# Rows of maxima sent through GpSimd's software queue, with a new table of shifts for the order of work

## The chip, the cores and the metric

The kernel runs on the 8 NeuronCores of one Trainium2 chip. Each core works on one of 8 batch elements and the cores never talk to each other. A core has five engines, each with an instruction queue of its own that is worked off in order: PE (TensorE, matrix products; PEld is its load of weights, which overlaps), DVE (VectorE), ACT (ScalarE), POOL (GpSimd) and SP (SyncE, which here only issues transfers, DMAs). The metric is the device time in us of the slowest core; lower is better.

## The reference, cut to what matters

Six blocks in a row, each `x = x + block(layernorm(x))`, on x of 512 rows by 256 columns per core:

```python
x = x + attn(ln(x), causal, rotary positions)          # attention 0, 16 heads of 16
x = x + xattn(ctx, ln(x))                              # attention 1, keys and values from ctx
x = x + ffn(ln(x), 768 hidden, silu gate, int weights) # gated
x = x + attn(ln(x), causal, linear position bias)      # attention 2
x = x + xattn(ln(x), ctx, ctx, group_prob, mask)       # attention 3, weights times group_prob
x = x + ffn(ln(x), 1024 hidden, gelu, ternary weights) # ternary
# each attention, per head:
att = softmax(q @ k.T * 16 ** -0.5 + bias_and_mask)    # (attention 3: att = att * group_prob)
y = att @ v
```

Softmax needs the largest score of every row ahead of the exponential. The kernel finds it in a first product of queries and keys, and feeds it as three more rows of the operand into a second product, whose result is then already reduced by the maximum.

## The kernel before, in words

**Tiling.** The work is cut into 12 units n: block n // 2, half n % 2 of the 512 rows. An attention unit has 4 groups g of 4 heads. For a group the program does, in this order: `search` (PE, keys by queries into a bank of PSUM, L1241, L1244), `max` (DVE, L1008, or L1005 in attention 3), `neg` (DVE, the negated maxima split into three bf16 parts, L1022 to L1029), `turn_neg` (PE, transposes them, L1251), `take_neg` (ACT, copies them to `mrows`, L836), `max_rows` (a DMA from `mrows` to the three top rows of `qs`, 6 KB, 32 times in all), and then for each key tile `scores` (PE, L1268, with mask products L1271, L1273), `exp` (ACT, L846, to `probs`) and `values` (PE, L1303 to L1306, into `acc`). In attention 3 the probabilities are first multiplied by group_prob: half of the heads on DVE (`weigh_v`), half on POOL (`weigh_p`, L780). `scores` of a group wait for its `max_rows`.

**Queries and keys.** After `project` (PE, L1208) and `take` (ACT, L807) the float32 values are split into three bf16 parts: `cast1`, `cast2` (ACT, L828), `part1`, `part2` (DVE for q, L975; POOL for k, L752, L757). `stack` sends each part by 3, 2 and 1 DMAs of 128 KB into the rows of `qs` or `ks` (six per unit and operand). `cast1` of the next unit waits until the stacks of the one before have landed, since the buffer `parts` is shared. `slopes` is a small DMA of position rows into `qs`. `search` waits for slopes and for all stacks of its unit.

**What sets the order.** `Plan` (from L160) lists every step with engine, cost and dependences, and schedules them once, when the program is built: on the engine that is free next it takes, of the steps that can start within `PATIENCE`, the one of the highest rank, reduced by `EAGER` times its start. A rank is the longest path to the end plus a shift from the table `HURRY`, by stage and unit. The lists in `order` then are the engines' programs. The planner's costs set the order and nothing else.

**Queues.** In the kernel before, SP issues everything but `load_gated` (L713 to L715) and `load_mask` (L720, L721), which POOL issues. SP's transfers go through the hardware queue q1, POOL's through the software queue q0. `max_rows` stands in SP's list among the stacks, and SP waits there for `take_neg`.

Of the kernel before, what the change touches and what calls it, by code (L numbers as in the profile page):

```python
# [31 lines left out]
HG = H // G  # L32
# [17 lines left out]
R_MAX = R_POS + 2  # L50
K_SEARCH, K_ALL = R_MAX, R_MAX + 3
# [17 lines left out]
def half_of(n):  # L69
    return n % 2  # L70
# [90 lines left out]
class Plan:  # L161
# [5 lines left out]
    PATIENCE = {"act": 100, "dve": 150, "pool": 50, "pe": 0, "sp": 150}  # L167
    EAGER = 2.0
# [5 lines left out]
    HURRY = {**{("other", n): v for n, v in {0: -200, 3: -2300, 5: -292400, 6: -47600, 7: -300, 8: 37900, 9: 28600, 10: -29700, 11: 2800}.items()},  # L174
              **{("front", n): v for n, v in {0: 28500, 2: 739800, 3: 1300, 4: -32500, 5: 216900, 6: -2200, 7: 26000, 8: 379400, 9: 8800, 11: -400}.items()},
              **{("merge", n): v for n, v in {0: 143600, 2: -1000, 3: 1300, 4: -1100, 6: 596200, 7: 278200, 8: -900, 9: -36100}.items()},
              **{("q", n): v for n, v in {0: 6300, 1: -3000, 2: 107000, 3: 400, 6: 130300, 7: -77200, 8: 124100, 9: 190600}.items()},
              **{("k", n): v for n, v in {0: 4600, 1: -46900, 2: 800, 3: 168700, 7: 403600, 8: 43200, 9: 1400}.items()},
              **{("v", n): v for n, v in {0: 58400, 1: 6100, 2: 171100, 3: -1300, 6: 1900, 7: 3100, 8: -611200, 9: 3400}.items()},
              **{("search", n): v for n, v in {0: 160100, 1: -900, 2: -78600, 7: 115800, 8: 5200, 9: -1300}.items()},  # L180
              **{("weights", n): v for n, v in {0: -500, 1: -529900, 2: 600, 6: -3100, 7: -2900, 8: -3300, 9: -1900}.items()}}
# [71 lines left out]
    def attention(self, n, act, dve, pool):  # L253
# [33 lines left out]
        for g in range(G):  # L287
# [14 lines left out]
            op(("max_rows", n, g), "sp", 800, [("take_neg", n, g)], work=20)  # L302
# [71 lines left out]
    def schedule(self):  # L374
# [74 lines left out]
        for e, names in self.order.items():  # L449
            for name in names:  # L450
                kind = f"{name[0]}_{e}"
                if e == "sp" or name[0].startswith("load"):
                    kind = "_".join(map(str, (name[0], *name[1:2])))
                    if name[0] == "max_rows":
                        kind = f"max_rows{GROUP_NO[name[1:]] % 4}"
                    if name[0] == "stack":
                        kind = f"stack_{name[2]}{name[3]}"
                    if name[0] == "store":
                        kind = "store"
                self.kind[name] = kind  # L460
                self.nth[name] = count.get(kind, 0)
                count[kind] = count.get(kind, 0) + 1
# [6 lines left out]
class Decoder:  # L469
# [88 lines left out]
    def ended(self, *op):  # L558

        transfer = self.plan.engine[op] == "sp" or op[0].startswith("load")  # L560
        return self.sem[self.plan.kind[op]], (self.plan.nth[op] + 1) * (16 * self.transfers(op) if transfer else 1)
# [58 lines left out]
    def sync_program(self, sp):  # L620
        d = self.dram
        for op in self.plan.order["sp"]:
# [3 lines left out]
            def move(dst, src):  # L626
                sp.dma_start(dst, src).then_inc(done, 16)  # L627
# [55 lines left out]
            elif kind == "max_rows":  # L683
                g = op[2]
                if self.unmet(sp, "take_neg", n, g):
                    sp.wait_ge(*self.ended("take_neg", n, g))
                move(self.qs[R_MAX:K_ALL, half_of(n), HG * g:HG * g + HG, :], self.mrows[:, GROUP_NO[n, g] % 4, :])
# [13 lines left out]
    def pool_program(self, pool):  # L701
# [3 lines left out]
        for op in self.plan.order["pool"]:  # L705
# [47 lines left out]
            elif kind == "part2":  # L753
# [3 lines left out]
                nc.gpsimd.tensor_tensor(self.parts[x][:, 2], self.f32[x][:], self.parts[x][:, 1], ALU.subtract).then_inc(done, 1)  # L757
            elif kind == "vinit":
# [696 lines left out]
```

## Time and profile before

| | us |
|---|---|
| median of 3 runs | 408.86 (408.18 to 409.71) |
| profiled execution, its own time | 405.27 |
| span of its slowest core (core 1) | 403.5 |
| spans of the 8 cores | 399.3 to 403.5 |
| busy in that span: PE, DVE, ACT, POOL | 338.0, 293.7, 226.3, 97.7 |

The span runs from the first to the last instruction of a core; 1.8 us of the execution lie around it. A busy PE is a PE with a matmul in its pipeline, at whatever clock was granted. In the span the stages follow each other about so: start and attention 0 to 102 us, attention 1 to 175, gated block to 222, attention 2 to 290, attention 3 to 372, ternary block to the end; neighbours overlap by some units' work.

### The profile page before, as it was taken

How to read it: one execution, taken by the hardware profiler on the slowest of the kernel's cores; microseconds unless marked ns; L12 is line 12 of the kernel's file. 1: busy time of each engine (PE TensorE's matmuls, PEld its weight loads, DVE VectorE, ACT ScalarE, POOL GpSimd, SP SyncE). 2: the span in 40 equal slices, each digit the busy share in tenths (PEclk: the TensorE clock that was granted, in tenths of full speed). 3: DMA queues.
4: the chain of work that ended last, by engine and by line, in shares of the span. 5: the costliest groups of instructions: out<-in, count | busy, mean ns of one | idle time of the engine just before them, and what ended most of it. 6: DMA issues, size and time to landing. Idle time of an engine off the chain costs nothing.

```text
span 403.5 us, 7612 instructions; the slowest of 8 cores (399.3 to 403.5 us)
## 1 busy us (share of the span) xinstructions
PE 338.0 (84%) x2786; PEld 207.2 (51%) x2786; DVE 293.7 (73%) x702; ACT 226.3 (56%) x494; POOL 97.7 (24%) x94
## 2 busy tenths in 40 slices
PE   1941798799998999989995899899999889888573
PEld 0731655365454434468884664555555434444343
DVE  3583936574798797342343899999989999986695
ACT  1231153566556868654330383477989779974443
POOL 1462130230020000102422200200263655567000
PEclk9995889899999999999999999999999999999859
DMA  6469999776024100346799573060004100000001
GB/s 164 109 88 143 156 145 205 84 105 81 4 93 95 27 3 2 94 102 98 81 119 205 111 84 34 2 81 1 5 2 62 19 2 4 1 2 0 2 0 52
DMA packets 33384, 26.90 MB, mean 67 GB/s; under 512 B 3882, under 2 KB 31786, under 8 KB 33322
## 3 DMA queue, kind: packets, MB, share of 16 engines
q1 hardware_dynamic: 30964, 23.81, 37.1%
q0 software_dynamic: 2384, 2.62, 4.1%
q8 instruction: 22, 0.36, 0.4%
q14 instruction: 14, 0.11, 0.1%
HBM read 14.95 MB, written 0.52 MB: 38 GB/s over the span
## 4 chain that ended last, share of the span: by engine, by line
PE 49%; DVE 20%; DMA 14%; issue 5%; ACT 5%; SPq 3%; POOL 3%; POOLq 0%; ACTq 0%; DVEq 0%
PE e L1268 9%; PE bank L1241 8%; PE acc L1306 7%; DMA ks<-parts_k 6%; DVE mx L1008 5%; DVE bank L1005 4%; PE bank L1208 4%; PE bank L1324 3%; SPq L627 3%; PE acc L1304 3%; PE bank L1337 2%; DMA qs<-in_slopes 2%; DMA qs<-mrows 2%; ACT probs L846 2%; DMA ident<-in_ident 2%
## 5 line engine op out<-in xcount | busy, mean ns | idle before, releaser
L846 ACT ACTIVATE probs<-e 128x512 f32<-128x512 f32 x224 | 117.8, 565 | 40.0 <-PE e L1268 19.6
L1008 DVE TENSOR_REDUCE mx<-bank 128x1 f32<-128x512 f32 (+3 forms) x152 | 91.1, 655 | 18.7 <-PE bank L1244 14.4
L1268 PE MATMUL e<-qs,ks 101*128 101x256 bf16 x448 | 88.6, 267 | 7.4 <-ACT probs L846 5.4
L1241 PE MATMUL bank<-ks,qs 98*128 98x512 bf16 (+3 forms) x256 | 73.9, 354 | 21.8 <-DMA qs<-in_slopes 13.9
L1268 PEld LDWEIGHTS e<-qs,ks 101*128 101x128 bf16 x448 | 39.6, 98 | 45.9 <-ACT probs L846 22.6
L780 POOL TENSOR_TENSOR wprobs<-probs,gT 128x512 f32<-128x512 f32 x32 | 46.6, 1466 | 59.7 <-ACT probs L846 31.1
L1241 PEld LDWEIGHTS bank<-ks,qs 98*128 98x128 bf16 x256 | 25.4, 102 | 49.1 <-issue 25.2
L1306 PE MATMUL acc<-probs,v 128*32 128x256 f32 (+1 forms) x640 | 48.5, 374 | 0.7 <-ACT probs L846 0.7
L1005 DVE CUSTOM_DVE_ANT_0 bank<-bank,mneg 128x512 f32<-128x512 f32 x64 | 42.7, 715 | 1.6 <-PE bank L1241 1.3
L730 POOL TENSOR_SCALAR veps<-mv 128x2 f32<-128x2 f32 x12 | 2.6, 217 | 140.5 <-DVE mv L939 140.5
L856 ACT ACTIVATE bank<-bank,mx 128x512 f32<-128x512 f32 x48 | 31.3, 655 | 0.5 <-DVE mx L1005 0.4
L1273 PE MATMUL e<-maskT,mats 128*128 128x256 bf16 x128 | 30.9, 273 | 0.0
L780 DVE TENSOR_TENSOR wprobs<-probs,gT 128x512 f32<-128x512 f32 x32 | 25.4, 811 | 3.8 <-PE acc L1304 1.8
L1244 PE MATMUL bank<-mats 128*128 128x128 bf16 x128 | 26.9, 239 | 0.0
L1208 PE MATMUL bank<-xnT,weights 128*128 128x256 f32 x96 | 25.3, 416 | 1.8 <-ACT xnT L794 1.8
L836 ACT ACTIVATE mrows<-bank 12x256 bf16<-12x256 bf16 x32 | 11.7, 365 | 19.4 <-PE bank L1251 19.2
L1208 PEld LDWEIGHTS bank<-xnT,weights 128*128 128x128 f32 x96 | 19.4, 209 | 5.8 <-issue 1.3
L1271 PE MATMUL e<-mats 128*128 128x128 bf16 x128 | 22.0, 220 | 0.0
L1304 PE MATMUL acc<-wprobs,v 128*32 128x256 f32 x256 | 20.4, 388 | 1.4 <-DVE wprobs L780 1.2
L1306 PEld LDWEIGHTS acc<-probs,v 128*32 128x32 f32 x640 | 12.8, 108 | 16.2 <-issue 12.9
L828 ACT ACTIVATE parts_k<-f_k 128x512 bf16<-128x512 f32 x16 | 10.1, 630 | 18.6 <-DMA ks<-parts_k 13.2
L752 POOL TENSOR_TENSOR f_k<-f_k,parts_k 128x512 f32<-128x512 f32 x8 | 9.3, 1164 | 43.2 <-ACT parts_k L828 43.2
(124 smaller groups left out, 524.1 us busy)
## 6 DMA issues: line engine op xcount, KB each, us to landing
qs<-parts_q SPq DMA_DIRECT2D x48, 128.0 KB, 4.5
ks<-parts_k SPq DMA_DIRECT2D x48, 128.0 KB, 6.0
weights<-in_w_attn SPq DMA_DIRECT2D x8, 512.0 KB, 5.7
ffn_area<-in_w SPq DMA_DIRECT2D x2, 1024.0 KB, 8.0
bias_row<-in_b_attn SPq DMA_DIRECT2D x4, 256.0 KB, 7.3
gT<-in_gT SPq DMA_DIRECT2D x1, 1024.0 KB, 6.5
ffn_area<-in_w_down POOLq DMA_DIRECT2D x1, 768.0 KB, 13.6
x<-in_x SPq DMA_DIRECT2D x2, 256.0 KB, 5.7
```

What stands on the lines that cost most here:

```text
L780: ops.tensor_tensor(self.wprobs[:, u % 2, heads, :], self.probs[:, u % PROBS, heads, :], self.gT[:, kt:kt + 1, self.columns(n)].broadcast_ ...
L846: nc.scalar.activation(self.probs[:, u % PROBS, 2 * i:2 * i + 2, q0:], self.e[(2 * u + i) % E_BANKS][:, :, q0:], ACT.Exp, scale=ISCALE).th ...
L856: nc.scalar.activation(bank[:], bank[:], ACT.Exp, bias=least, scale=-1.0, accum_out=self.total[:, half_of(n), g, qt, h:h + 1]).then_inc(do ...
L1005: ins = nc.vector.tensor_tensor_reduce(bank[:], bank[:], self.mneg[:, TH * half_of(n) + qt, :], -ISCALE, HIGHEST, ALU.add, ALU.min, out)
L1008: ins = nc.vector.tensor_reduce(out, bank[:, 0:keys * len(heads)].rearrange("p (h c) -> p h c", c=keys), AX.X, ALU.max)
L1208: ins = mm(bank[:, o * HALF:(o + 1) * HALF], self.weights[:, slot, m, f, o * P:(o + 1) * P], src[:, f, :], start=f == 0, stop=f == F - 1)
L1241: ins = mm(out, self.qs[0:K_SEARCH, half_of(n), h, qt * P:(qt + 1) * P], self.ks[0:K_SEARCH, attention_of(n) % 2, h, 0:keys], start=True, ...
L1244: ins = mm(out[:, keys - P:], self.diag, self.tri_qk, start=False, stop=True)
L1268: ins = mm(out[:, q0:], self.ks[0:K_ALL, attention_of(n) % 2, h, kt * P:(kt + 1) * P], self.qs[0:K_ALL, half_of(n), h, q0:], start=True, s ...
L1273: ins = mm(out, self.diag_mask, self.maskT[:, kt, self.columns(n)], start=False, stop=True)
L1304: ins = mm(out, vh, self.wprobs[:, u % 2, hh, :], start=first and not summed, stop=last, tile_position=at)
L1306: ins = mm(out, vh, self.probs[:, u % PROBS, hh, q0:], start=first, stop=last, tile_position=at)
```

## The change

`max_rows` is planned on POOL (cost 1000, landing 1250 later, by the planner's figures) and POOL's program now waits for `take_neg` and issues the transfer, with the same source, destination and size. SP's program loses it. Beside that, `PATIENCE`, `EAGER` and the table `HURRY` get other numbers, so that the order of steps changes on all engines. No step is added or removed.

```diff
-    PATIENCE = {"act": 100, "dve": 150, "pool": 50, "pe": 0, "sp": 150}
-    EAGER = 2.0
+    PATIENCE = {"act": 50, "dve": 150, "pool": 700, "pe": 100, "sp": 400}
+    EAGER = 5.0
...
-              **{("search", n): v for n, v in {0: 160100, 1: -900, 2: -78600, 7: 115800, 8: 5200, 9: -1300}.items()},
+              **{("search", n): v for n, v in {0: -124600, 1: -14600, 2: -13400, 3: 2400, 6: 26700, 7: -3700, 8: 2600, 9: 300}.items()},
...
-            op(("max_rows", n, g), "sp", 800, [("take_neg", n, g)], work=20)
+            op(("max_rows", n, g), "pool", 1000, [("take_neg", n, g)], late=1250)
...
-            elif kind == "max_rows":
-                g = op[2]
-                if self.unmet(sp, "take_neg", n, g):
-                    sp.wait_ge(*self.ended("take_neg", n, g))
-                move(self.qs[R_MAX:K_ALL, half_of(n), HG * g:HG * g + HG, :], self.mrows[:, GROUP_NO[n, g] % 4, :])
...
+            elif kind == "max_rows":
+                g = op[2]
+                if self.unmet(pool, "take_neg", n, g):
+                    pool.wait_ge(*self.ended("take_neg", n, g))
+                pool.dma_start(self.qs[R_MAX:K_ALL, half_of(n), HG * g:HG * g + HG, :], self.mrows[:, GROUP_NO[n, g] % 4, :]).then_inc(done, 16)
```

What the new table does to the order, at three places.

SP at the start, the stacks of unit 0 (`qs<-parts_q`, `ks<-parts_k`), then the slopes rows and the context. Before:

```order
13 L627 DMA ks<-parts_k 16x16x256 x3
14 L627 DMA qs<-parts_q 16x8x512 x2
15 L627 DMA ks<-parts_k 16x16x256 x2
16 L627 DMA qs<-parts_q 16x8x512
17 L627 DMA ks<-parts_k 16x16x256
18 L627 DMA qs<-in_slopes 2x4096
19 L627 DMA ctxT<-in_ctxT 128x2x512
```

After:

```order
12 L627 DMA qs<-in_slopes 2x4096
13 L627 DMA qs<-parts_q 16x8x512 x6
14 L627 DMA ks<-parts_k 16x16x256 x6
15 L627 DMA ctxT<-in_ctxT 128x2x512
```

The slopes go ahead of all stacks, and the six of q ahead of the six of k, where they alternated.

ACT in attention 0, from the first part of unit 2's keys (`parts_k`, `cast1` and `cast2`) to the first part of unit 3's. Before:

```order
18 L828 ACTIVATE parts_k<-f_k 128x512
19 L846 ACTIVATE probs<-e 128x512 x2
20 L866 ACTIVATE o_sum<-acc 128x256
21 L846 ACTIVATE probs<-e 128x2x128 x2
22 L828 ACTIVATE parts_k<-f_k 128x512
23 L807 ACTIVATE f_k<-bank,bias_col 128x256 x2
24 L846 ACTIVATE probs<-e 128x512 x2
25 L866 ACTIVATE o_sum<-acc 128x256
26 L846 ACTIVATE probs<-e 128x2x128 x2
27 L836 ACTIVATE mrows<-bank 12x256
28 L846 ACTIVATE probs<-e 128x512
29 L828 ACTIVATE parts_k<-f_k 128x512
```

After:

```order
31 L828 ACTIVATE parts_k<-f_k 128x512
32 L846 ACTIVATE probs<-e 128x512
33 L874 ACTIVATE oT<-bank 128x512
34 L846 ACTIVATE probs<-e 128x512 x2
35 L828 ACTIVATE parts_k<-f_k 128x512
36 L807 ACTIVATE f_k<-bank,bias_col 128x256 x2
37 L846 ACTIVATE probs<-e 128x512 x3
38 L846 ACTIVATE probs<-e 128x2x128 x2
39 L846 ACTIVATE probs<-e 128x512
40 L836 ACTIVATE mrows<-bank 12x256
41 L828 ACTIVATE parts_k<-f_k 128x512
```

All of it stands later in ACT's list, behind unit 0's last exponentials, and between unit 2's second cast and unit 3's first stand six exponentials of unit 1 where there were five of unit 0.

PE at the end of the gated block (`ffn_area`, the down product of unit 5) and the first search of attention 2 (L1241). Before:

```order
483 L1224 MATMUL bank<-weights,ctxT 128x256 x4
484 L1344 MATMUL bank<-ffn_area 128x256 x12
485 L1241 MATMUL bank<-ks,qs 128x128
486 L1244 MATMUL bank<-mats 128x128
```

After:

```order
474 L1344 MATMUL bank<-ffn_area 128x256 x12
475 L1224 MATMUL bank<-weights,ctxT 128x256 x8
476 L1191 MATMUL bank<-ident,xn 128x128 x4
477 L1208 MATMUL bank<-xnT,weights 128x256 x8
478 L1241 MATMUL bank<-ks,qs 128x128
479 L1244 MATMUL bank<-mats 128x128
```

Two products of the values, the transposes of unit 7 and its two projections now stand between the down product and the search.

On POOL the 32 transfers stand between its other work: four ahead of `load_gated`, two behind it, one behind `load_mask`, and from the second group of attention 3 on seven of them among the 32 products of `weigh_p`. On DVE the steps that quantize the ternary block's weights (`quant_w`, six of them, L1101 to L1105) move from attention 2 (four of them ahead of unit 7's searches) to attention 3, two of them to its last group.

## Rows read from the trace of the kernel before

**Rows 1.** Busy time by stretch: PE, PEld, DVE, ACT, POOL; clock, DMA share, GB/s.

```profile
42.00:62.00 20.00, 17.40 (x139) 11.82 (x138) 12.21 (x33) 7.48 (x19) 5.07 (x6) 0.90 1.03 149
62.00:102.00 40.00, 35.77 (x339) 20.62 (x337) 24.28 (x64) 22.41 (x50) 6.06 (x7) 0.96 0.77 115
222.00:290.00 68.00, 62.96 (x590) 37.69 (x588) 64.05 (x160) 42.03 (x98) 5.43 (x6) 0.99 0.33 47
290.00:372.00 82.00, 74.22 (x670) 40.33 (x668) 72.57 (x176) 67.31 (x167) 48.40 (x37) 1.00 0.08 11
```

**Rows 2.** Timeline of PE: start, us, what; idle time ahead and its releaser.

```profile
54.07 0.27 PE L1268 MATMUL e<-qs,ks 101*128 101x256 bf16 x1
...
72.95 0.23 PE L1268 MATMUL e<-qs,ks 101*128 101x128 bf16 x1 [4.20 <-ACT probs L846]
...
112.97 0.60 PE L1268 MATMUL e<-qs,ks 101*128 101x256 bf16 x4
...
125.79 0.61 PE L1268 MATMUL e<-qs,ks 101*128 101x256 bf16 x4 [1.43 <-DMA qs<-mrows]
...
219.74 0.22 PE L1241 MATMUL bank<-ks,qs 98*128 98x128 bf16 x1 [4.48 <-DMA ks<-parts_k]
...
360.77 0.27 PE L1268 MATMUL e<-qs,ks 101*128 101x256 bf16 x1
```

**Rows 3.** Chain of waits that ended last, two pieces: start, us, what.

```profile
31.29 7.33 DMA qs<-in_slopes
...
118.72 7.02 DMA qs<-mrows
```

**Rows 4.** Timeline of SP's issues: start, us of issuing, transfer.

```profile
25.52 0.57 SPq L627 DMA_DIRECT2D ks<-parts_k  x1
...
30.66 0.58 SPq L627 DMA_DIRECT2D ks<-parts_k  x1
...
46.08 0.83 SPq L627 DMA_DIRECT2D qs<-mrows  x1
...
110.45 0.75 SPq L627 DMA_DIRECT2D qs<-mrows  x1
...
358.54 0.70 SPq L627 DMA_DIRECT2D qs<-mrows  x1
```

**Rows 5.** Timeline of ACT at the start and in attention 0.

```profile
21.99 0.63 ACT L828 ACTIVATE parts_q<-f_q 128x512 bf16<-128x512 f32 x1 [2.48 <-DVE f_q L975]
...
43.57 0.37 ACT L836 ACTIVATE mrows<-bank 12x256 bf16<-12x256 bf16 x1 [2.59 <-PE bank L1251]
...
71.78 0.63 ACT L828 ACTIVATE parts_k<-f_k 128x512 bf16<-128x512 f32 x1 [4.43 <-DMA ks<-parts_k]
```

**Rows 6.** Timeline of DVE at the start.

```profile
22.65 0.98 DVE L975 TENSOR_TENSOR parts_q<-f_q,parts_q 128x512 bf16<-128x512 f32 x1 [0.69 <-ACT parts_q L828]
```

**Rows 7.** Timeline of POOL at the start.

```profile
28.35 1.15 POOL L757 TENSOR_TENSOR parts_k<-f_k,parts_k 128x512 bf16<-128x512 f32 x1
```

**Rows 8.** Stretches of the start, columns as in the first group.

```profile
24.00:26.00 2.00, 0.80 (x4) 0.37 (x2) 1.85 (x5) 1.19 (x3) 0.43 (x1) 1.00 0.00 0
...
28.00:37.00 9.00, 0.00 (x0) 0.00 (x0) 3.61 (x5) 0.84 (x2) 3.11 (x3) 0.54 1.21 115
```

**Rows 9.** Groups by line on POOL: count, busy us, mean ns, idle ahead.

```profile
L780 POOL TENSOR_TENSOR wprobs<-probs,gT 128x512 f32<-128x512 f32 x32 | 46.6, 1466 | 59.7 <-ACT probs L846 31.1 <-PE acc L1304 28.6
...
L713 POOL DMA_DIRECT2D wg<-in_w_gate x1 | 1.0, 951 | 12.9 <-DMA ks<-parts_k 12.9
```

**Rows 10.** The page's DMA issues: count, KB each, median us to landing.

```profile
weights<-in_w_attn SPq DMA_DIRECT2D x8, 512.0 KB, 5.7
...
maskT<-in_maskT POOLq DMA_DIRECT2D x1, 512.0 KB, 5.7
```

**Rows 11.** Groups by line on DVE, the first of three quantizing steps.

```profile
L1101 DVE TENSOR_SCALAR ffn_area<-ffn_area,winv 128x2048 f32<-128x2048 f32 x2 | 2.6, 1280 | 0.0
```

More of the change, by code:

```diff
@@ L173 @@
              **dict.fromkeys(("project_v", "take_v"), "v")}
[L174 to L179, printed above, removed]
-              **{("search", n): v for n, v in {0: 160100, 1: -900, 2: -78600, 7: 115800, 8: 5200, 9: -1300}.items()},
-              **{("weights", n): v for n, v in {0: -500, 1: -529900, 2: 600, 6: -3100, 7: -2900, 8: -3300, 9: -1900}.items()}}
+    HURRY = {**{("other", n): v for n, v in {0: 20100, 1: -166100, 2: 13500, 3: 5000, 4: -6200, 5: -13400, 6: 76900, 7: 31000, 8: -25700, 9: -300, 10: -4600, 11: 22200}.items()},
+              **{("front", n): v for n, v in {0: -10200, 1: 1100, 2: -3300, 3: 5000, 4: -1700, 5: -1100, 6: -2000, 7: -2000, 8: 107500, 9: 25900, 10: -6600, 11: 400}.items()},
+              **{("merge", n): v for n, v in {0: 61300, 1: 67300, 2: -395000, 3: 63400, 5: 34400, 6: -2000, 7: 1700, 8: -1800, 9: -43400}.items()},
+              **{("k", n): v for n, v in {0: -9100, 1: -18000, 2: -15100, 3: 169900, 6: -500, 7: 43000, 8: -1900, 9: -8100}.items()},
+              **{("v", n): v for n, v in {0: 200, 1: -400, 2: -50900, 7: 1400, 8: -41200, 9: -11100}.items()},
+              **{("search", n): v for n, v in {0: -124600, 1: -14600, 2: -13400, 3: 2400, 6: 26700, 7: -3700, 8: 2600, 9: 300}.items()},
+              **{("weights", n): v for n, v in {0: -15800, 1: -663500, 2: -121900, 7: -17000, 8: -400}.items()},
+              **{("q", n): v for n, v in {1: 37700, 2: 1000, 3: 24600, 6: 98100, 7: 11800, 8: 180500, 9: 27200}.items()}}
     TABLE, SWITCH = {"exp": "exp", "total": "exp", "silu": "silu", "gelu": "gelu"}, 1300
@@ L451, in schedule @@
                 kind = f"{name[0]}_{e}"
-                if e == "sp" or name[0].startswith("load"):
+                if e == "sp" or name[0] == "max_rows" or name[0].startswith("load"):
                     kind = "_".join(map(str, (name[0], *name[1:2])))
@@ L558, in ended @@
     def ended(self, *op):
-        transfer = self.plan.engine[op] == "sp" or op[0].startswith("load")
+        transfer = self.plan.engine[op] == "sp" or op[0] == "max_rows" or op[0].startswith("load")
         return self.sem[self.plan.kind[op]], (self.plan.nth[op] + 1) * (16 * self.transfers(op) if transfer else 1)
```

## The prediction, made before the changed kernel ran

> **What bounds the kernel now.** I read the busy time by stretch first [rows 1]. From 42 us on PE is the fullest engine, and what it idles is short: 2.60 us of the 20 up to 62, 4.23 of the 40 up to 102. In attention 2 DVE is as full (64.05 of 68 us), in attention 3 PE, DVE and ACT are all near 70 of 82. So time can be won only where PE or DVE stands still. The timeline of PE shows where that is [rows 2]: 4.20 us ahead of 72.95, 1.43 ahead of 125.79, 4.48 ahead of 219.74. The largest hole is at the start: PE has nothing to do from 25 us [rows 8] until the first search, which waits for the slopes rows, issued at 31.29 and landed 7.33 us later, at 38.62 [rows 3].
>
> **The change part by part.**
>
> *What leaves SP, what comes to POOL.* SP loses 32 issues of about 0.75 us [rows 4], 24 us of issuing, and every wait for take_neg that held later stacks in its list. POOL gains 32. The trace has no small transfer on POOL. Its largest issue there took 0.95 us, for a transfer of 384 KB [rows 9], so 0.75 to 0.95 us each, or 24 to 30 us of an engine that is idle for three quarters of the span. Only attention 3 is different, where POOL is busy 48.40 of 82 us [rows 1]; seven issues there make it 55, no bound.
>
> *The start.* The stacks of q are ready as before: second cast ends at 22.62 [rows 5], second part at 23.63 [rows 6]. In the old list they stood behind the first stack of k, which waited until 25.52 [rows 4], and the 16 DMA engines moved nothing from 24 to 26 [rows 8]. In the new list the three late stacks of q are issued from 22.65 and fill that hole. Nine stacks of 128 KB are left when the first three of q are through, before 24 [rows 8]; at the 115 GB/s of 28 to 37 us [rows 8] one takes 131,072 B / 115 GB/s = 1.14 us, nine take 10.3, so from 24.5 (an estimate: the issue at 22.65 and the time that the queue takes to begin) they move until 34.8, and with 0.5 us of landing 35.3. The last part of k is made at 29.50 [rows 7], early enough. The slopes are long there. The search starts at 35.3 instead of 38.7 (the old end of the wait, 38.62, and a step of 0.1): **−3.3 us**, between −2 and −3.6.
>
> *The first groups.* Their rows of maxima were taken by 43.94 [rows 5], but issued at 46.08 [rows 4] behind stacks of unit 1, into a queue that was full (DMA share 1.03) [rows 1]; the first scores started at 54.07 [rows 2]. PE filled the time with two projections, which now stand later. Issued by POOL the rows need not stand behind SP's backlog. I expect the first scores near 44 and take back most of the 2.60 us that PE idles up to 62 [rows 1]: **−2.0**, between +4 (next but one paragraph) and −4 (with the clock, granted at 0.90 in that stretch).
>
> *The blocked ACT.* At 71.78 ACT starts unit 3's first cast after 4.43 us of waiting for unit 2's stacks [rows 5]; exponentials stood behind it, and PE idled 4.20 us [rows 2]. In the new order more exponentials stand between the two casts, and all of it comes when load_gated's transfers are over. **−3.5**, between 0 and −4.2; I leave 0.7 for a shorter wait.
>
> *The row transfer of 7.02 us* at 118.72 [rows 3] was issued right behind two loads of weights in the same queue and cost PE 1.43 us [rows 2]. In its own queue: **−1.4**, between 0 and −1.4.
>
> *Before attention 2.* PE idled 4.48 us for the last stack of unit 6's keys [rows 2]. Now transposes and projections of unit 7 fill it; the keys come about one gate product later, since one of those moved ahead of their projections. **−3.0**, between 0 and −6 (the stacks of unit 7 come earlier too).
>
> *What the software queue costs.* From issue to use a quiet row transfer on SP took at most 2.5 us: issued at 110.45, used at 112.97, and the last one 358.54 to 360.77 [rows 2, 4]. These are the first and the last of 11 groups where PE came to the scores within 3.5 us of the issue; the other 21 have more air. On POOL I add 0.1 us for issuing, up to half a product of weigh_p (1.47 us [rows 9]) in attention 3, and an unknown difference in landing. The lower bound of that is 0: 512 KB landed in 5.7 us from either queue [rows 10]. The upper bound is 5.7 − 2.0 = 3.7 us, the quickest landing of a POOL transfer there is against a quiet row transfer. I take 0.8 in all, near the lower bound, since equal sizes landed equally. With 0.7 us of air on the mean in the 11 tight groups, spread unevenly, **+3.0**, between 0 and +33.
>
> The Trainium skill, in DMA: Bandwidth & Descriptors, under Specifications, gives the first byte of a GpSimd transfer about 1 us, against 0.6 us from SP. By that the difference in landing would be an estimated 0.4 us, the extra 0.9 with my other two parts, and the sum about the same; no run here shows it.
>
> *Quantizing.* Four steps of 1.28 us [rows 11] move from the gap ahead of unit 7's searches into attention 3, where DVE has 9.4 us of air, two others to its end. **+1.0**, between 0 and +4.
>
> Sum: −3.3 − 2.0 − 3.5 − 1.4 − 3.0 + 3.0 + 1.0 = −9.2 us. The profiled execution took 405.27 us, and lies 3.6 below the median of the runs, 408.86. It would become 396.1, and the median 399.7.
>
> **The rivals.**
>
> *The lead is lost again before 102.* If the full DMA engines hold the rows as long as SP's queue did, then with take_neg at 40.6 (43.94 less 3.3) and 7.2 us of transfer (the 7.02 above is one of that kind) the first scores start at 47.8, and PE, whose searches end by 43.5 without projections to fill in, idles 4.3 us. And unit 3's stacks of k, unit 2's of q and the mask now meet: 12 times 1.14 is 13.7 us, 2.4 more than the time that there is. −9.2 + 4.3 + 2.4 gives −2.5: 406.4 us. For it: DMA share 1.03 there. Against: 512 KB of POOL's landed as fast as 512 KB of SP's [rows 10], so POOL's queue is not the slower one as such.
>
> The Trainium skill (DMA: Bandwidth & Descriptors, Queues, rings and completion order) says that a DMA engine goes round the queues packet by packet; by that rule the rows would pass the backlog and this rival falls. The trace before does not decide it for a small transfer.
>
> *POOL is late with every row: slower.* POOL waits in order. A row stands behind a product of weigh_p, the next product behind the row's wait for take_neg, and PE's values behind that product. With an extra x per row the 11 tight groups cost 11 × (x − 0.7); the gains less quantizing, 12.2 us, are gone at x = 1.8. With x = 2.3 the sum is −12.2 + 17.6 = +5.4: 414 us. For it: 0.75 to 0.95 us of issuing, products of 1.47, and a bound of 3.7 on landing. Against: POOL idles 28.6 us in attention 3 for PE [rows 9], and the new order was made for a later landing.
>
> *DVE holds up POOL's issues.* A quantizing step writes 2048 columns in 1.28 us [rows 11], and in attention 3 some now run when a row is to be issued. If POOL cannot issue meanwhile, four rows lose 1.28 us each, 5 us at most: 402 to 405 us.
>
> The Trainium skill, in SBUF — State Buffer, under "SBUF: two separate sides", says that GpSimd cannot write a transfer's descriptors while DVE runs an operation that takes their shared port. No POOL issue in this trace stands beside such an operation.
>
> *Neither queue matters* and the order is as good as the old one: 408.9 us.
>
> **How the numbers follow.** A measurement of this kernel can tell about 0.5%, 2 us, from no change: same is 406.8 to 410.9. Forecast 0.53 (399.7, own range 394 to 405); lost lead 0.20, half of it under 406.8; slow POOL 0.15; DVE's hold 0.05; no effect 0.07. Faster: 0.53 + 0.10 + 0.05 = 0.68. Same: 0.10 + 0.07 = 0.17. Slower: 0.15. The range goes from 391.5 (all gains near their ends, queue free of cost) to 411, which leaves the slow case out, and little at the low end.
>
> **What would show it.** Search of unit 0 starts near 35.3 us, first scores near 44, and no idle PE of over 2 us up to 102 after that; ACT's cast of unit 3's keys without a wait of 4 us; no PE wait for keys of 4.5 us ahead of attention 2. Rows of maxima on POOL: 0.75 to 0.95 us to issue, used within 3 us in quiet stretches. It is wrong if PE or PEld wait for qs<-mrows for more than 8 us in all, or if weigh_p in attention 3 gets later and PE busy there falls under 72 of 82 us.

## The result, and the profile after

The changed kernel is slower. Beside the kernel before on the same chip its runs were 1.0487 times as long, with a 95% interval of 1.0359 to 1.0615; measured once more among the experiments, 1.0415 (1.0378 to 1.0452), 424.86 us against 408.08. The forecast was 399.7 with a range to 411.0. (The first median, 436.08 us of four runs from 426.0 to 439.27, holds executions in which the cores of a die ran at a lower clock; the ratios leave these out.) The profiled execution took 426.0 us, its slowest core's span 424.2.

Busy time by stretch of the changed kernel, the stretches of [rows 1]:

```profile
42.00:62.00 20.00, 10.13 (x100) 6.61 (x97) 7.22 (x23) 5.14 (x13) 2.47 (x5) 0.74 0.77 112
62.00:102.00 40.00, 34.59 (x276) 22.95 (x278) 27.73 (x66) 19.43 (x43) 13.03 (x16) 0.96 0.83 114
222.00:290.00 68.00, 57.72 (x501) 35.50 (x504) 51.72 (x131) 31.77 (x71) 10.28 (x14) 0.92 0.45 73
290.00:372.00 82.00, 73.53 (x652) 39.15 (x644) 76.79 (x183) 69.02 (x174) 41.77 (x36) 0.98 0.07 12
```

PE is busy 10.13 of the first 20 us, where it was 17.40, and at a lower granted clock, 0.74 instead of 0.90. The timeline of PE says what it waits for; these rows answer to [rows 2]:

```profile
36.75 0.27 PE L1241 MATMUL bank<-ks,qs 98*128 98x128 bf16 x1 [11.98 <-DMA ks<-parts_k]
52.71 0.40 PE L1268 MATMUL e<-qs,ks 101*128 101x256 bf16 x1 [8.58 <-DMA qs<-mrows]
92.66 0.61 PE L1268 MATMUL e<-qs,ks 101*128 101x256 bf16 x2 [5.25 <-ACT probs L846]
240.90 0.40 PE L1268 MATMUL e<-qs,ks 101*128 101x256 bf16 x1 [4.34 <-DMA qs<-mrows]
386.64 1.08 PE L1304 MATMUL acc<-wprobs,v 128*32 128x256 f32 x8 [2.66 <-DVE wprobs L780]
```

The search starts 2.0 us earlier. Then PE stands 8.58 us ahead of the first scores (52.71) and 4.34 ahead of unit 6's (240.90), both times for a row transfer. The chain of waits has these transfers (start, us), which answer to [rows 3]:

```profile
42.24 10.42 DMA qs<-mrows
60.28 1.76 DMA qs<-mrows
232.99 7.87 DMA qs<-mrows
```

The same view of all 32: issuing engine with min, median and max ns of one issue, then who waited, and the time to landing.

```profile
L757 POOL DMA_DIRECT2D qs<-mrows x32: 545/552/765, 42.2 to 373.3; - x32
...
  PEld e L1268: 14.6, 5
  PE e L1268: 12.9, 2
...
DMA to landing us min/median/max: 1.7/1.7/10.4
```

So the software queue is quick where it is quiet, 1.7 us in the median, and slow in the places where the change hoped for it. What SP had issued there, just ahead of 42.24 and 232.99 us:

```profile
35.64 1.80 SPq L627 DMA_DIRECT2D qs<-parts_q  x3
37.49 3.99 SPq L627 DMA_DIRECT2D ks<-parts_k  x6
41.53 0.62 SPq L627 DMA_DIRECT2D weights<-in_w_attn  x1
...
219.12 1.13 SPq L627 DMA_DIRECT2D ffn_area<-in_w  x2
228.30 4.71 SPq L627 DMA_DIRECT2D ks<-parts_k  x6
```

Six stacks of 128 KB and 512 KB of weights in the first place, 2 MB of weights and six stacks in the second. In the first place the row landed at 52.66, just behind the last of the six stacks (52.38) and ahead of the weights (53.89).

### The profile page after: what moved, and what is told of

Same layout as the page of the kernel before. It is cut to its first block, busy times and chain, and to the rows that moved or that the text cites. A ratio compares the mean times of both kernels' runs of the same rounds, so it can differ in the third digit from the quotient of the medians.

```text
span 424.2 us, 7609 instructions; the slowest of 8 cores (415.8 to 424.2 us)
## 1 busy us (share of the span) xinstructions
PE 346.4 (82%) x2786; PEld 209.8 (49%) x2786; DVE 301.5 (71%) x702; ACT 227.7 (54%) x494; POOL 115.6 (27%) x126
## 4 chain that ended last, share of the span: by engine, by line
PE 42%; DVE 19%; DMA 17%; ACT 8%; issue 8%; POOL 3%; SPq 3%; POOLq 0%; ACTq 0%; DVEq 0%
DMA ks<-parts_k 8%; PE e L1268 7%; PE bank L1241 7%; PE acc L1306 6%; PE bank L1208 5%; DMA qs<-mrows 5%; DVE bank L1005 3%; ACT probs L846 3%; DVE mx L1008 3%; PE bank L1324 3%; SPq L627 3%; DMA qs<-parts_q 3%; DVE wprobs L780 2%; ACT bank L856 2%; PE bank L1337 2%
## 5 line engine op out<-in xcount | busy, mean ns | idle before, releaser
L1268 PE MATMUL e<-qs,ks 101*128 101x256 bf16 x448 | 90.5, 274 | 20.0 <-DMA qs<-mrows 12.9
L1241 PE MATMUL bank<-ks,qs 98*128 98x512 bf16 (+3 forms) x256 | 74.8, 358 | 16.5 <-DMA ks<-parts_k 12.1
L1268 PEld LDWEIGHTS e<-qs,ks 101*128 101x128 bf16 x448 | 40.7, 100 | 58.9 <-ACT probs L846 24.9
L757 POOL DMA_DIRECT2D qs<-mrows x32 | 18.4, 575 | 160.1 <-ACT mrows L836 154.5
L1241 PEld LDWEIGHTS bank<-ks,qs 98*128 98x128 bf16 x256 | 25.7, 103 | 45.8 <-issue 19.5
L780 DVE TENSOR_TENSOR wprobs<-probs,gT 128x512 f32<-128x512 f32 x32 | 30.9, 984 | 5.4 <-PE acc L1304 5.3
L1273 PE MATMUL e<-maskT,mats 128*128 128x256 bf16 x128 | 31.9, 280 | 0.0
L1304 PE MATMUL acc<-wprobs,v 128*32 128x256 f32 x256 | 21.8, 412 | 4.0 <-DVE wprobs L780 4.0
L1208 PEld LDWEIGHTS bank<-xnT,weights 128*128 128x128 f32 x96 | 20.5, 221 | 7.6 <-issue 1.9
L1271 PE MATMUL e<-mats 128*128 128x128 bf16 x128 | 23.8, 231 | 0.0
L1306 PEld LDWEIGHTS acc<-probs,v 128*32 128x32 f32 x640 | 12.9, 108 | 15.9 <-issue 12.4
L866 ACT ACTIVATE o_sum<-acc 128x256 f32<-128x256 f32 x32 | 12.2, 383 | 15.7 <-PE acc L1304 8.5
L1324 PE MATMUL bank<-weights,oT 128*128 128x256 f32 x64 | 18.7, 444 | 0.7 <-ACT oT L874 0.7
## 6 DMA issues: line engine op xcount, KB each, us to landing
ffn_area<-in_w SPq DMA_DIRECT2D x2, 1024.0 KB, 12.7
```

What stands on the lines that cost most here:

```text
L780: ops.tensor_tensor(self.wprobs[:, u % 2, heads, :], self.probs[:, u % PROBS, heads, :], self.gT[:, kt:kt + 1, self.columns(n)].broadcast_ ...
L1208: ins = mm(bank[:, o * HALF:(o + 1) * HALF], self.weights[:, slot, m, f, o * P:(o + 1) * P], src[:, f, :], start=f == 0, stop=f == F - 1)
L1241: ins = mm(out, self.qs[0:K_SEARCH, half_of(n), h, qt * P:(qt + 1) * P], self.ks[0:K_SEARCH, attention_of(n) % 2, h, 0:keys], start=True, ...
L1268: ins = mm(out[:, q0:], self.ks[0:K_ALL, attention_of(n) % 2, h, kt * P:(kt + 1) * P], self.qs[0:K_ALL, half_of(n), h, q0:], start=True, s ...
L1273: ins = mm(out, self.diag_mask, self.maskT[:, kt, self.columns(n)], start=False, stop=True)
L1306: ins = mm(out, vh, self.probs[:, u % PROBS, hh, q0:], start=first, stop=last, tile_position=at)
```

## Experiments

In the diffs `ahead(plan, engine, first, names)` is a helper that moves the steps `names` in an engine's finished list to the place directly ahead of `first`; everything else keeps its order. Ratios are against the kernel before on the same chip.

**The change once more**, unchanged:

> The changed kernel once more beside the kernel before, so that the experiments stand against a narrower interval: 424 to 432 us.

424.86 us, as told above.

**Queue and order apart.** The two halves of the change, each alone: the old order with the rows moved into POOL's list, and the new order with the rows moved into SP's, each at the time at which the planner has take_neg end.

```diff
+        for name in [x for x in self.deps if x[0] == "max_rows"]:
+            self.order[self.engine[name]].remove(name)
+            to, at = self.order["pool"], self.done["take_neg", *name[1:]]    # "sp" in the other kernel
+            to.insert(next((i for i, y in enumerate(to) if self.start[y] > at), len(to)), name)
```

> Order of the kernel before on PE, DVE, ACT and SP, to the instruction; only the 32 transfers of the rows of maxima go through GpSimd's software queue. Theory A (a row waits in the DMA engines for whatever was issued before it, in any queue, and the new order left PE without work meanwhile): the rows of the first groups, issued near 44.3 us, land near 52 to 54 as they did from SP, the later quiet ones in 1.7 us; PE has its old fill-in work, so 405 to 412 us. Theory B (the software queue as such costs the loss, the new order is good for some 12 us): 420 us or more, with first scores later than 54 us.

> Order of the changed kernel on PE, DVE, ACT, to the instruction; the 32 transfers of the rows go through SP's hardware queue as before the change. Theory A: PE still stands at the first scores of units 0 and 6 for 5 to 9 us, and 420 to 432 us stay. Theory B: with the software queue gone the order shows its worth, 397 to 405 us.

Queue alone: 411.75 us, 1.0085 (1.0041 to 1.0128). Order alone: 425.64 us, 1.0444 (1.0381 to 1.0507), as long as the whole change. The loss is the order's. The queue costs 3.5 us in the old order and nothing that shows in the new one.

More than half of that lies in attention 3: from unit 8's first scores to those of unit 9's last group the traces have 76.7 us with the queue and 74.4 before. Unit 8's groups start at the same distances in both, to 0.02 us; the loss comes in unit 9. There a product of `weigh_p` stands behind a row in POOL's list and waits with it for `take_neg`. With the queue, and before:

```profile
338.75 0.58 POOL L757 DMA_DIRECT2D qs<-mrows  x1 [2.35 <-ACT mrows L836]
339.36 4.20 POOL L780 TENSOR_TENSOR wprobs<-probs,gT 128x512 f32<-128x512 f32 x3
```

```profile
334.80 4.75 POOL L780 TENSOR_TENSOR wprobs<-probs,gT 128x512 f32<-128x512 f32 x3 [2.11 <-PE acc L1304]
```

Counted from unit 8's first scores (290.04 and 286.35) the product starts 0.9 us later, and the first scores of unit 9's third group come 1.4 us later. The last group adds 0.9: its row took 2.78 us to land, where the other seven of these two units took 1.6 to 2.2, and PE waited 0.70 for it. Seven of the eight rows of units 8 and 9 were issued 0.3 us after their take_neg; the one that was 1.3 late delayed nothing.

**Three queues for the same row.** The new order with the rows issued by ACT, in a hardware queue of its own, right behind take_neg; and the same with the old order.

```diff
+            to = self.order["act"]
+            to.insert(to.index(("take_neg", *name[1:])) + 1, name)
```

> The changed kernel, but each row transfer is issued by ACT in its own hardware queue, right behind take_neg. Theory A: the rows of groups 0 and 1 still land at 51 to 53 us behind unit 1's stacks, PE idles 7 to 9 us there, 420 to 430 us in all. If the software queue alone were held up (theory B): landed within 3 us, first scores at 44 to 46 us, 408 to 416 us in all.

> Order of the kernel before, each row transfer issued by ACT in its own hardware queue right behind take_neg; no wait of SP for take_neg is left. Theory A: no gain at the first scores (54 us, bounded by the load), a little at the rows that stood behind weights or behind SP's waits: 403 to 410 us. Theory B: rows of hardware queues pass the load, first scores at 46 to 49 us, 396 to 404 us. Against both: 32 issues of 0.6 us on ACT, 19 us, of which attention 2 and 3 could show some: up to 416 us.

439.01 us, 1.0753 (1.0702 to 1.0804), and 419.62 us, 1.0285 (1.0223 to 1.0347). The first row in the chains of waits, issued by SP (order alone) and by ACT:

```profile
41.43 11.20 DMA qs<-mrows
```

```profile
41.45 10.49 DMA qs<-mrows
```

POOL's took 10.42. The issuing queue makes no difference to a row that has a load in front of it. The rest of ACT's loss I put down to the price of issuing, which I had named as a risk and bounded too low; no run separates it: 32 issues of 0.73 us that stand ahead of exponentials (the view by tile of the ACT kernel in the new order):

```profile
L836 ACTq DMA_DIRECT2D qs<-mrows x32: 728/729/1208, 41.4 to 389.1; - x32
```

**The load taken away.** If a row waits for what was issued before it, less must be issued before it. SP holds unit 1's stacks of k, and with them the weights that stand behind them in its list, until the second group's take_neg has ended.

```diff
+                if op == ("stack", 1, "k", 0):
+                    sp.wait_ge(*self.ended("take_neg", 0, 1))
```

> The changed kernel with one wait more on SP: the six stacks of unit 1's keys, and all that SP issues behind them, are held until the second group's take_neg has ended (about 44.4 us). Theory A (rows wait for what was issued before them): only unit 1's stacks of q are ahead, so the row transfer issued at 42.2 lands near 46 instead of 52.7, the first scores start near 46, the 8.58 us hole of PE shrinks to 2 or less, and unit 1's keys land near 59, when its searches are not yet due; 3 to 7 us less than the changed kernel, about 421 to 425. If it is the time that POOL's queue takes under work of DVE or POOL itself (rival), the row lands at 50 or later as before and nothing is won.

422.52 us, 1.0351 (1.0303 to 1.0399). The first row in the chain, and PE's timeline:

```profile
40.20 3.38 DMA qs<-mrows
```

```profile
43.63 0.28 PE L1268 MATMUL e<-qs,ks 101*128 101x256 bf16 x1 [1.54 <-DMA qs<-mrows]
...
56.19 0.40 PE L1268 MATMUL e<-qs,ks 101*128 101x256 bf16 x1 [4.18 <-DMA qs<-mrows]
```

The mechanism is shown: the same transfer in the same queue takes 3.38 us instead of 10.42, and the first scores start at 43.63, the "near 44" of the prediction. Of the 9 us won there 2.6 arrive at the end (1.0415 less 1.0351, a difference just at the limit of what the intervals can tell): the third group's row now stands behind the held stacks (4.18).

**Work for the hole.** In the old order PE makes two projections ahead of the first scores. The next two kernels move one of them there again, with turn_neg of groups 2 and 3; the first also fills the hole at unit 6, the second also puts the projections' weights ahead of unit 1's stacks of k in SP's list, where the kernel before has them. Both also hand out the banks of PSUM anew for the changed order, an effect that no run separates.

```diff
+    ahead(plan, "pe", ("scores", 0, 0, 0, 1), [("search", 0, 3, 2), ("search", 0, 3, 1), ("turn_neg", 0, 2), ("turn_neg", 0, 3), ("project", 2, "k")])
+    ahead(plan, "act", ("exp", 0, 0, 0, 1), [("take_neg", 0, 2), ("take_neg", 0, 3), ("take", 2, "k")])
+    ahead(plan, "pe", ("scores", 6, 0, 0, 1), [("turn_neg", 6, 2), ("turn_neg", 6, 3), ("project_v", 7)])    # first kernel
+    ahead(plan, "act", ("exp", 6, 0, 0, 1), [("take_neg", 6, 2), ("take_neg", 6, 3)])                         # first kernel
+    ahead(plan, "sp", ("stack", 1, "k", 0), [("load_qk", 1)])                                                 # second kernel
```

> The changed kernel with PE's and ACT's order repaired at two places: ahead of the first scores of unit 0 PE does the last searches, turn_neg of groups 2 and 3 and the projection of unit 2's keys, ahead of those of unit 6 turn_neg of its groups 2 and 3 and the product of unit 7's values; queues as in the changed kernel. Theory A (the loss is that PE stands with nothing in front of the late rows): the rows land as late as before, first scores at 52 to 53, but 4 us of work lie in the first hole and 2 to 3 in the second; 418 to 424 us. Rival (the hole at the start is not on the path that sets the end, the loss is in attention 3 and at the end): 425 to 428.

> The changed kernel with the weights of unit 2's projections ahead of unit 1's stacks of k in SP's list, as in the kernel before, and with the last searches, turn_neg of groups 2 and 3 and the projection of unit 2's keys ahead of the first scores on PE. Theory (PE's hole is there because the operand of the work that would fill it was put behind the stacks): the projection starts near 49 instead of 53.5, the first scores at 53 as in the changed kernel, 3 to 4 us of work are done by then and kept: 419 to 422 us. Rival (the fill-in work is not on the path): 424 to 426 as the changed kernel.

425.05 us, 1.0405 (1.0341 to 1.0468), and 425.35 us, 1.045 (1.0402 to 1.0499): nothing won by either. The projection in the two timelines, the first kernel's and the second's:

```profile
53.46 3.75 PE L1208 MATMUL bank<-ctxT,weights 128*128 128x256 f32 x8 [5.10 <-issue]
```

```profile
48.23 3.34 PE L1208 MATMUL bank<-ctxT,weights 128*128 128x256 f32 x8
```

In the first it waits at the hole's end: its weights were behind the stacks too. In the second it runs in the hole, as expected, and the first scores start at 51.41; yet the total stays. So work in the hole of 8.58 us does not bring it back, and my theory of its price falls. What is left is seen in the stretch from the first search to unit 2's first scores, which holds the same products of PE in every kernel (x591 to x593; columns as in [rows 1]). Before, then the second kernel, then the changed kernel:

```profile
38.00:113.00 75.00, 66.83 (x592) 40.71 (x593) 49.46 (x124) 36.80 (x83) 13.23 (x14) 0.93 0.74 112
```

```profile
35.60:117.00 81.40, 70.62 (x593) 42.88 (x593) 49.72 (x122) 37.14 (x82) 18.28 (x23) 0.88 0.70 101
```

```profile
36.70:120.10 83.40, 67.65 (x591) 42.02 (x592) 49.60 (x121) 36.56 (x82) 18.35 (x23) 0.89 0.71 99
```

Against the kernel before, PE idles 10.8 us instead of 8.2 (7.5 of these behind the first search, which starts at 38.71), and is busy 3.8 us longer for the same products, at a clock of 0.88 instead of 0.93. Against the changed kernel it idles 5.0 us less, but is busy 3.0 us longer.

**The blocked cast.** The changed kernel's mask (1 MB) held until unit 2's queries have landed:

```diff
+                pool.wait_ge(*self.ended("stack", 2, "q", 2))
...
+    ahead(plan, "pool", ("max_rows", 2, 0), [("load_mask",)])
```

> The changed kernel with the two transfers of the mask (1 MB) issued when unit 2's queries have landed, near 105 instead of 80. Theory (the cast of unit 3's keys, which stood 4.43 us behind the gated block's weights before, stands behind the mask now): stack(2,k) lands at 85 to 86 instead of 88.75, ACT's wait at 88.86 (3.46 us) and PE's hole at 90 (3.16 us; 5.25 in the first profile) go, 420 to 423 us. Rival: the stacks alone hold the cast, 424 to 426.

421.63 us, 1.0364 (1.033 to 1.0398); against 1.0415 that is again just at the limit of what the intervals can tell. ACT's cast of unit 3's keys, [rows 5], in the changed kernel and in this one:

```profile
91.49 0.63 ACT L828 ACTIVATE parts_k<-f_k 128x512 bf16<-128x512 f32 x1 [5.55 <-DMA ks<-parts_k]
```

```profile
85.01 0.63 ACT L828 ACTIVATE parts_k<-f_k 128x512 bf16<-128x512 f32 x1 [0.23 <-DMA ks<-parts_k]
```

The new order had put the cast behind another load: the gated block's weights before, the mask after, whose first half was issued at 80.45, ahead of the last of unit 2's stacks (81.76). The size varies: in the second profile of the changed kernel the wait is 3.46 us.

**Units 0 to 3, and the rest.** Two lists put together, rows on SP: all steps of units 0 to 3 from one kernel, all later ones, the quantizing among them, from the other. These two hand out the banks of PSUM anew as well.

```diff
+        part = iter([op for op in b.order[e] if early(op)])
+        plan.order[e] = [next(part) if early(op) else op for op in a.order[e]]
```

> Two orders put together, rows of maxima on SP throughout: units 0 to 3 and their loads in the order of the kernel before, everything from unit 4 on in the order of the changed kernel. Theory: the loss has two halves, the first groups' hole and what follows from it up to unit 3 (7 to 12 us there, of which the gated block takes back 3 to 5), and attention 2's entry with attention 3's quantizing (10 to 13 us). Then this kernel takes 417 to 422. Rival (all of it comes from the start): 408 to 411.

> The other way round, rows on SP: units 0 to 3 in the order of the changed kernel, everything from unit 4 on in the order before. Theory: the loss of the first half that the gated block does not take back, 411 to 417 us. Rival (all of it comes from the start): 423 to 427. Both hybrids together should lose about what the new order alone lost, 17.5 us, if the halves add.

Late part new: 420.76 us, 1.031 (1.0269 to 1.0351), or 12.7 us. Early part new: 420.08 us, 1.0267 (1.0215 to 1.0319), or 10.9 us. Together 23.6, where the new order as a whole lost 18.1: each half loses alone, and some of it hides behind the other. In the kernel with the late part new, PE again waits for unit 6's first row, here issued by SP:

```profile
240.34 0.39 PE L1268 MATMUL e<-qs,ks 101*128 101x256 bf16 x1 [5.13 <-DMA qs<-mrows]
```

**Quantizing.** The changed kernel with the six steps at their old places, as near as its order allows, and the kernel before with them at their new ones (the edit of the first; the second moves the same six steps the other way):

```diff
+    ahead(plan, "dve", ("norm_o", 6, 3), [("quant_w", 0, 0), ("quant_w", 0, 1)])
+    ahead(plan, "dve", ("max", 7, 0, 7), [("quant_w", 0, 2), ("quant_w", 1, 0)])
+    ahead(plan, "dve", ("max", 7, 2, 4), [("quant_w", 1, 1)])
+    ahead(plan, "dve", ("max", 8, 1, 6), [("quant_w", 1, 2)])
```

> The changed kernel with the six quantizing steps at the places where the kernel before has them (four ahead of unit 7's maxima, one in unit 7, one in unit 8); all else as in the changed kernel. My prediction priced the move at 1.0 us, so 425 to 426. Rival (it is what attention 3 and the end lose): the wait of 2.66 us for the last group's probabilities goes, attention 3 gets 3 to 6 us shorter, attention 2 up to 5 us longer; 418 to 424.

> The kernel before with the six quantizing steps at the places that the change gives them (three in unit 8's second group, one in its third, one each in unit 9's last two groups); all else as before. The prediction gave the move 1.0 us, between 0 and 4: 408 to 412. Theory now (DVE has no air in attention 3 where these fall, and attention 2 gives nothing back, since four of them lay under waits there): 5 to 8 us, 413 to 416, half of it between the last rows and the last products of attention 3.

426.41 us, 1.0447 (1.0377 to 1.0517), no gain; and 418.97 us, 1.0296 (1.0255 to 1.0336), **12.0 us** for a move that I had priced at 1.0. DVE's timeline of that second kernel, one of the first three steps and the last two:

```profile
290.95 1.23 DVE L1105 TENSOR_SCALAR w<-ffn_area 128x2048 bf16<-128x2048 f32 x1
...
371.06 1.86 DVE L1103 TENSOR_SCALAR ffn_area<-ffn_area 128x2048 f32<-128x2048 f32 x1
372.85 3.44 DVE L780 TENSOR_TENSOR wprobs<-probs,gT 128x512 f32<-128x512 f32 x2
376.21 2.29 DVE L1105 TENSOR_SCALAR w<-ffn_area 128x2048 bf16<-128x2048 f32 x1
```

Three steps, with one maximum between them, stand in the middle of unit 8's second group's maxima (its scores start 17.1 us after the first group's, 11.3 before), and the last two in front of products that PE waits for. From unit 7's to unit 8's first scores nothing came back: 29.6 us in both. At their old place four of the steps lie under waits; with the steps gone DVE stands there, in the same kernel:

```profile
245.36 0.21 DVE L1047 RECIPROCAL inv<-bank 128x8 f32<-128x8 f32 x1 [2.18 <-PE bank L1312]
...
248.33 0.21 DVE L1047 RECIPROCAL inv<-bank 128x8 f32<-128x8 f32 x1 [2.43 <-PE bank L1312]
```

In the changed kernel's order the steps put back start only at 255.15 us (240.61 in the kernel before) and run on until 260.5, straight ahead of unit 7's maxima: attention 3 gets about 6 us shorter and unit 7 comes about 6 us later.

The 12.0 us are as many as the late part lost (12.7), but not in the same place. Five marks in PE's timeline show where each kernel falls behind (medians of the eight cores of one profiled execution; us, behind the kernel before):

| | unit 3's first scores | unit 6's | unit 8's | last values of attention 3 | end |
|---|---|---|---|---|---|
| the kernel before, at | 145.0 | 228.5 | 285.4 | 369.9 | 401.9 |
| changed | +4.7 | +10.4 | +9.3 | +18.8 | +18.6 |
| changed, once more | +2.3 | +9.8 | +8.7 | +17.4 | +19.0 |
| late part new | +0.4 | +9.3 | +8.2 | +14.4 | +14.6 |
| quantizing alone | −0.2 | +0.7 | +2.5 | +11.4 | +12.9 |

The changed kernel loses 2 to 5 us up to unit 3, 6 to 8 us from there to unit 6's first scores, and 9 us in attention 3. The late part alone loses 9 us ahead of unit 6's scores and 6 in attention 3; quantizing alone loses 9 of its 12.9 in attention 3. So the quantizing does not account for the late part's loss: the way into attention 2 is the larger part of it, and no experiment takes that by itself.

**What of the change is good, and a version that beats both.** The start of SP's list alone, in the kernel before; then also the two loads moved away from stacks that ACT waits for; then that with the rows on POOL.

```diff
+    ahead(plan, "sp", ("stack", 0, "q", 0), [("slopes", 0)])
+    ahead(plan, "sp", ("load_ctx",), [("stack", 0, "k", part) for part in range(3)])
+    ahead(plan, "pool", ("rstd", 2), [("load_gated",)])    # second and third kernel
+    ahead(plan, "pool", ("rstd", 3), [("load_mask",)])      # second; in the third ahead of ("max_rows", 2, 0)
...
-                if self.unmet(pool, "stack", 1, "k", 2):
-                    pool.wait_ge(*self.ended("stack", 1, "k", 2))
+                if self.unmet(pool, "stack", 3, "k", 2):
+                    pool.wait_ge(*self.ended("stack", 3, "k", 2))
...
+                pool.wait_ge(*self.ended("stack", 2, "q", 2))    # ahead of the mask
```

> The kernel before with the start of SP's list alone as in the change: slopes ahead of all stacks, the six stacks of unit 0's q ahead of the six of k. The prediction's first term: search(0,0) at 35.3 to 36.8 instead of 38.7, and all 2 to 3.3 us kept to the end: 405 to 407. Rival (the first scores wait for the load, which does not get less): the search starts earlier, the first scores stay near 54, 408 to 409.

> The kernel before with the start of SP's list as in the change, and the gated block's weights and the mask issued later by POOL: the weights when unit 3's keys have landed (about 80 us instead of 55), the mask when unit 2's queries have (about 102 instead of 82.6). My reading: ACT's cast of unit 3's keys waits for unit 2's stacks because 1.5 MB of weights lie in front of them; without these the stacks land 4 to 6 us earlier, PE's hole of 6.52 us at 72.65 shrinks to under 2, and 3 to 5 us of it reach the end: 400 to 403. Rival (the stacks themselves, six of 128 KB behind one another, are what ACT waits for): 405 as with the start alone.

> The kernel that beat both (start of SP's list as in the change, the gated block's weights and the mask issued later), with the rows of maxima on POOL's software queue. Theory: the queue is no help, because what holds rows are loads in the DMA engines, and costs the 2 to 4 us that it cost in attention 3: 399 to 402 us. Rival (with less load in front of the rows the queue, whose quiet transfers land in 1.7 us against 1.9 from SP, gains): 394 to 397.

Start alone: 405.22 us, 0.9929 (0.9911 to 0.9947). With the loads: **397.51 us, 0.9755 (0.9715 to 0.9795)**. With the rows on POOL as well: 402.1, 0.9893 (0.9848 to 0.9938). The second kernel's stretches:

```profile
36.00:105.20 69.20, 64.07 (x590) 39.54 (x587) 48.69 (x123) 36.38 (x82) 13.26 (x14) 0.97 0.84 117
```

```profile
62.00:102.00 40.00, 39.27 (x386) 22.77 (x385) 28.96 (x77) 25.53 (x57) 8.64 (x10) 1.00 0.70 98
```

From the first search (35.66) to unit 2's first scores it needs 69.6 us, where the kernel before needs 74.3; in the stretches shown, whose edges are rounded, it idles 5.1 instead of 8.2 and is 2.8 us less busy, at a clock of 0.97. The hole of 4.20 in [rows 2] is gone. No load was made smaller; each was issued behind the stacks that ACT waits for.

The third kernel decides against the rival of its expectation: the software queue costs even here, by the two ratios 1.4% or 5.6 us.

## Why the prediction was wrong, point by point

- **The start, −3.3: right.** Alone it gives 2.9 us (0.9929 of 408.18; 2.2 to 3.6), with the search at 35.53.
- **The software queue, +3.0: right in size, partly by luck.** 3.5 us (1.7 to 5.2) in the old order. I had charged each tight row with a later issue and a later landing (and counted 11 tight groups, where PE's timeline has 12). A quiet row cost nothing: from the end of take_neg to unit 9's first scores it is 2.31 us from either queue. My estimate from the Trainium skill (DMA: Bandwidth & Descriptors, Specifications), 0.4 us more than from SP, is not borne out. The cost that the trace shows is the other half of my second rival, a product of weigh_p behind a row's wait, and one slow landing.
- **The first groups, −2.0: the step that failed first.** "Issued by POOL the rows need not stand behind SP's backlog" left SP's list out and forgot the DMA engines. The first rival named that mechanism, with 7.2 us for the transfer (10.42 measured) and 4.3 us of idle PE (8.58); it was sized too small, and I had let a rule weigh against it. That rule of the Trainium skill (DMA: Bandwidth & Descriptors, Queues, rings and completion order), by which an engine goes round the queues packet by packet, does not describe these rows: from three queues they took as long as the load ahead of them. Another section of that page, Issuing engines are not separate DMA queues, says that transfers of SP, ACT and GpSimd run on the same 16 engines and that another issuer saves only time of the issuing sequencer; the runs agree with it (10.42, 10.49 and 11.20 us).
- **The blocked ACT, −3.5: failed.** "All of it comes when load_gated's transfers are over" overlooked that the mask now stands there too. The wait did not go: 4.43 us before, 5.55 and 3.46 in two profiles of the changed kernel.
- **The row of 7.02 us, −1.4: right in place.** No wait stands there any more; but rows with 10.42 and 7.87 us came elsewhere.
- **Before attention 2, −3.0: the wrong sign.** The wait of 4.48 us for unit 6's keys is gone, and one of 4.34 for the first row came, behind the ternary block's weights and unit 7's stacks. From unit 3's to unit 6's first scores the changed kernel needs 6 to 8 us more than the kernel before, by the marks above; what makes up the part beyond that wait I did not find.
- **Quantizing, +1.0 with an upper bound of 4: the largest miss, 12.0 measured in the old order.** I had counted DVE's idle share in attention 3 ("9.4 us of air") as room. The steps fell not into that air but between maxima and products that PE waits for. What they cost in the new order stays open: attention 3 is 9 us longer there, but putting them back won nothing.
- **DVE holding POOL's issues: not seen.** POOL's issues of rows took 0.55 to 0.77 us throughout.

The sign that I had named did show it: PE and PEld waited 12.9 and 14.6 us for rows, where 8 was the bound. Of the sum, the order was to win 12.2 us (the sum without the queue's 3.0) and lost 18.1. What stays open: of the early half's 10.9 us, by the ratios the held keys give back 2.6 and the mask 2.1 in the changed kernel, both at the limit of what the intervals can tell; I did not separate the rest, and filling the hole did not find it. In the changed kernel itself only 2 to 5 us are lost by unit 3's first scores. Nor did I take the way into attention 2 by itself.

## What to carry to other kernels

In these kernels a transfer that someone waits for was late by about what had been issued ahead of it in any queue: try to move the big loads, not the small transfer. An engine's idle share is no room for a step; look at which instruction stands behind the step and who waits for that one. Price a reordered schedule by undoing it piece by piece, and see in a timeline where each piece falls behind: two equal totals can come from different places. The planner charges every row 1.25 us to land, where 1.7 to 10.42 were measured; that it chose the losing order for this reason is a guess that no run tests.

## What the hardware showed that I had not expected

- A 6 KB transfer took 1.7 us from POOL where nothing stood ahead of it, and 10.42, 10.49 and 11.20 us from POOL, ACT and SP behind the same stacks: nearly the order of issue, across queues. The order is not strict: with the weights ahead of the stacks the first row landed at 50.63, ahead of two stacks issued before it (52.03 and 52.75).
- For the same products PE was busy 64.07, 66.83 and 70.62 us at granted clocks of 0.97, 0.93 and 0.88, and it idled 5.1, 8.2 and 10.8 us in the three. In these three more idle time and a lower clock went together, but idle time does not set the clock alone: the changed kernel idled 15.8 us in this stretch, at 0.89, and was busy 67.65.
- DVE and POOL hold each other up. The quantizing steps of attention 3's last groups took 1.86 and 2.29 us beside weigh_p, 1.22 and 1.23 elsewhere, and POOL's last six products 11.26 us instead of 10.21. A DVE step on 8 columns took 1.25 us instead of 0.17 and ended with POOL's product (364.96 + 1.26 = 366.22), in the profile of the kernel with quantizing alone (the kernel before has two such steps, so the move did not bring them):

```profile
365.00 1.25 DVE L1024 SCALAR_TENSOR_TENSOR mr<-mx,mp 128x8 f32<-128x8 f32 x1
```

```profile
364.96 1.26 POOL L780 TENSOR_TENSOR wprobs<-probs,gT 128x512 f32<-128x512 f32 x1 [1.42 <-PE acc L1304]
```

  The Trainium skill (SBUF — State Buffer, SBUF: two separate sides) calls the pair of ports that these two engines share a lock held for a whole instruction; these rows agree. The prediction looked for that lock on POOL's issues, where it did not show, and not on its products, where it did.
